# Attention with a gated position bias: near key blocks transposed, far key blocks computed transposed by a second score matmul

### Which function is being tuned?

```python
buckets = _relative_position_bucket(N, N)          # 80 buckets; constant beyond a distance of under 200
pos_bias = jnp.transpose(rel_embed[buckets], (2, 0, 1))
proj = (ghs @ gru_W.T + gru_b).reshape(B, H, N, 2, 4).sum(-1)
gates = jax.nn.sigmoid(proj)
gate_a, gate_b = (gates[..., 0:1], gates[..., 1:2])
gate_out = gate_a * (gate_b * gru_const - 1.0) + 2.0
gated_bias = gate_out * pos_bias[None]             # the gate is one number per query
scores = jnp.einsum('bhid,bhjd->bhij', q, k) * scale + gated_bias
attn = jax.nn.softmax(scores, axis=-1)
out = jnp.einsum('bhij,bhjd->bhid', attn, v)
```

### What does the change do?

The functions of the attention are written anew, with the steps unrolled in place of the loops. A step still makes the full scores, adds the bias and takes the maximum over 1024 keys, in place in PSUM. The exponential now reads only the near key blocks (at most two blocks from the query's: 3 to 5 of 8, 4.25 on average) and no longer sums; these are turned and copied out. The far blocks are made by a second score matmul with the operands exchanged, so that keys lie on the partitions; the negated maximum of each query goes into three more rows of that contraction (120 to 122), by way of a transpose, a split in three and two transfers through DRAM, once in 16 steps. ScalarE takes the exponential of these blocks straight into the operand of the weighing. The sums come from a column of ones in the values; their reciprocals go through DRAM too, once in 16 steps. In a step of TensorE the order is: turn, weigh, far scores, next scores. There are three bias buffers in place of four. Below are the new functions; those that they replace are shown above, and only added lines are kept.

```diff
--- before.py
+++ after.py
...
+    ind[24:27] = 1
...
+    neg_d = dram("neg_d", [2, 3, 16, P], BF16)
+    rc_d = dram("rc_d", [2, 4, N // 2], F32)
...
+NU = HQ * B
+NR = 16
+NH = 2 * NU
+NX = NH * NR
+NEAR_A = (((0, 1), (0, 1), (0, 1, 2), (1, 2, 3)), ((4, 5, 6), (4, 5, 6), (4, 5), (5, 6)))
+NEAR_B = (((2,), (2, 3), (3, 4), (5, 4)), ((2, 3), (7, 3), (6, 7), (7,)))
+NEAR_AV = (((1, 0, 4), (2, 0, 2), (2, 2, 2), (0, 0, 3), (3, 1, 3), (4, 2, 2), (5, 3, 1)),
+           ((6, 0, 4), (5, 0, 2), (5, 2, 2), (7, 1, 3), (4, 0, 3), (3, 0, 2), (2, 0, 1)))
+FAR = ((((6, 0, 4),), ((7, 0, 4),), ((5, 0, 3), (3, 0, 1)), ((4, 0, 2), (0, 3, 1))),
+       (((1, 0, 4),), ((0, 0, 4),), ((2, 1, 3), (4, 3, 1)), ((3, 2, 2), (7, 0, 1))))
+NF = 4 * len(FAR[0])
+FAR_AV = (((0, 6, 0, 2, 0), (0, 6, 2, 2, 2), (1, 7, 0, 2, 0), (1, 7, 2, 2, 2), (2, 5, 0, 3, 0), (2, 3, 0, 1, 3), (3, 4, 0, 2, 0), (3, 0, 3, 1, 2)),
+          ((0, 1, 0, 2, 0), (0, 1, 2, 2, 2), (1, 0, 0, 2, 0), (1, 0, 2, 2, 2), (2, 2, 1, 3, 0), (2, 4, 3, 1, 3), (3, 3, 2, 2, 0), (3, 7, 0, 1, 2)))
+NEAR_N = len(NEAR_AV[0])
+AV_N = NEAR_N + len(FAR_AV[0])
+FAR_AT, AV_AT, RAW_AT, INV_AT, END_AT = 6, 10, 25, 29, 35
+assert REACH <= 2 * P and NF == NR and AV_N < NR
...
+def place(s, j, c):
+    if s == 0:
+        return 4 * j + c if j < 4 else 14 + c if j == 4 else 3
+    return 4 * (j - 4) + c if j >= 4 else 16 + c if j == 3 else 3
...
+def attend(nc, a, q_d, k_d, far_d, v_d, gate_d, slab_d, neg_d, rc_d, ot_d, ident, xg_d, acc_d, fill, filled):
+    NG, NFB = 3, 3
...
+        probs = [sb(f"probs{k}", [P, 5 * P]) for k in range(2)]
+        near_t = [sb(f"near_t{k}", [P, 4, 18, P]) for k in range(2)]
+        far_t = [sb(f"far_t{k}", [P, 4, 512]) for k in range(NFB)]
+        negm = [sb(f"negm{k}", [P, NR]) for k in range(2)]
+        nparts = sb("nparts", [NR, 3, P], BF16)
+        raw = sb("raw", [P, 512])
+        pa = es.enter_context(nc.psum_tensor("pa", [P, 4, P], F32))
+        pb = es.enter_context(nc.psum_tensor("pb", [P, 4, P], F32))
+        fb = es.enter_context(nc.psum_tensor("fb", [P, 512], F32))
+        po = es.enter_context(nc.psum_tensor("po", [P, 512], F32))
...
+        def where(x):
+            return x // 32, x // NR, x % NR
+        def due(x, at):
+            return x // NR - 1 - at // NR if x % NR == at % NR and 0 <= x // NR - 1 - at // NR < NH else None
+        def block_of(x):
+            return x // 4 % NI, x % 4
...
+            def place_neg(h):
+                k, s = h // 2 % 2, h % 2
+                sp.wait_ge(neg_split, h + 1)
+                sp.dma_start(neg_d[h % 2].rearrange("c r n -> r c n"), nparts[:]).then_inc(neg_out, 16)
+                sp.wait_ge(neg_out, (h + 1) * 16)
+                sp.dma_start(qs[k][120:123, :, s * 512:(s + 1) * 512], neg_d[h % 2].rearrange("c (h i) n -> c h (i n)", h=4)).then_inc(neg_in, 16)
+            def sums_out(h):
+                sp.wait_ge(raw_done, h + 1)
+                for hh in range(4):
+                    sp.dma_start(sums[32 * hh:32 * hh + 32, :], raw[32 * hh + D:32 * hh + D + 1, :].rearrange("p (q r) -> p q r", r=NR)).then_inc(sums_in, 16)
+            def recips_out(h):
+                sp.wait_ge(recip_done, h + 1)
+                sp.dma_start(rc_d[h % 2].rearrange("h (q r) -> (h q) r", r=NR), rsum[:]).then_inc(rc_out, 16)
+            def recips_in(h):
+                sp.wait_ge(rc_out, (h + 1) * 16)
+                if h >= 1:
+                    sp.wait_ge(ot_done, h)
+                for hh in range(4):
+                    sp.dma_start(rcb[32 * hh:32 * hh + 32, :], rc_d[h % 2, hh:hh + 1, :].to_broadcast([32, 512])).then_inc(rcb_in, 16)
+            def store(h):
+                g, b, s = h // 2 // B, h // 2 % B, h % 2
+                sp.wait_ge(ot_done, h + 1)
+                sp.dma_start(ot_d[g, b, :, s * 512:(s + 1) * 512], ot[h % 2][:]).then_inc(ot_stored[h % 2], 16)
...
+            for x in range(NX + NR + END_AT + 2):
+                u, h, r = where(x)
+                if due(x, 2) is not None:
+                    place_neg(due(x, 2))
+                if due(x, END_AT + 1) is not None:
+                    store(due(x, END_AT + 1))
+                if x % 32 == 22 and 2 <= u + 1 < NU:
+                    load_qk(u + 1)
+                if x % 32 == 26 and 2 <= u + 1 < NU:
+                    load_v(u + 1)
+                if x % (B * 32) == B * 32 - 2 and x // (B * 32) + 1 < HQ:
+                    load_slab(x // (B * 32) + 1)
+                if due(x, RAW_AT + 1) is not None:
+                    sums_out(due(x, RAW_AT + 1))
+                if due(x, INV_AT + 1) is not None:
+                    recips_out(due(x, INV_AT + 1))
+                if due(x, INV_AT + 3) is not None:
+                    recips_in(due(x, INV_AT + 3))
+                if x % 64 == 40 and x < NX:
+                    row = x // 64 * (FILL * RT)
+                    sp.dma_start(xg_d[row:row + FILL * RT, :].rearrange("(n p k) e -> p n (k e)", p=P, k=2),
+                                 fill[:].rearrange("p (o e) -> p o e", o=1).to_broadcast([P, FILL, 2 * XW])).then_inc(filled, 16)
...
+            def gated(x):
+                u, h, r = where(x)
+                i, hh = block_of(x)
+                if x % 32 == 0:
+                    pool.wait_ge(qk_in[u % 2], (u // 2 + 1) * QK)
+                if x % (B * 32) == 0:
+                    pool.wait_ge(slab_in, (u // B + 1) * 16)
+                if x >= NG:
+                    pool.wait_ge(max_done, x - NG + 1)
+                pool.tensor_scalar(gbias[x % NG][:, SIDE:SIDE + BAND], slab[:, hh, :], gs[u % 2][:, i, hh:hh + 1], 1.0,
+                                   ALU.mult, ALU.mult).then_inc(gbias_done, 1)
+            def split_neg(h):
+                pool.wait_ge(neg_read, h + 1)
+                if h >= 1:
+                    pool.wait_ge(neg_out, h * 16)
+                pool.tensor_copy(nparts[:, 0, :], nfull[:]).then_inc(neg_step, 1)
+                pool.wait_ge(neg_step, 3 * h + 1)
+                pool.tensor_tensor(nrest[:], nfull[:], nparts[:, 0, :], ALU.subtract).then_inc(neg_step, 1)
+                pool.wait_ge(neg_step, 3 * h + 2)
+                pool.tensor_copy(nparts[:, 1, :], nrest[:]).then_inc(neg_step, 1)
+                pool.wait_ge(neg_step, 3 * h + 3)
+                pool.tensor_tensor(nparts[:, 2, :], nrest[:], nparts[:, 1, :], ALU.subtract).then_inc(neg_split, 1)
+            for x in range(NX + NR):
+                if x < NX:
+                    gated(x)
+                if x >= NR and x % NR == NG:
+                    split_neg(x // NR - 1)
...
+            pe.wait_ge(consts_set, 8)
+            def scores(x):
+                u, h, r = where(x)
+                i, hh = block_of(x)
+                if x % 32 == 0:
+                    pe.wait_ge(qk_in[u % 2], (u // 2 + 1) * QK)
+                if x >= 2:
+                    pe.wait_ge(near_done, x - 1)
+                for c in range(2):
+                    mm = pe.matmul(sc[:, x % 2, c * 512:(c + 1) * 512], qs[u % 2][0:120, hh, i * P:(i + 1) * P],
+                                   ks[u % 2][0:120, hh, c * 512:(c + 1) * 512], start=True, stop=True)
+                mm.then_inc(scores_done, 1)
+            def turn(x):
+                u, h, r = where(x)
+                i, hh = block_of(x)
+                lo = max(i - 2, 0)
+                pe.wait_ge(near_done, x + 1)
+                if x >= 1:
+                    pe.wait_ge(copied_a, x)
+                for c, j in enumerate(NEAR_A[h % 2][i % 4]):
+                    mm = pe.transpose(pa[:, c, :], probs[x % 2][:, (j - lo) * P:(j - lo + 1) * P], ident[:])
+                mm.then_inc(turned_a, 1)
+                if x >= 1:
+                    pe.wait_ge(copied_b, x)
+                if r == 0 and h >= 1:
+                    pe.wait_ge(neg_read, h)
+                if r == NR - 1:
+                    turn_neg(h)
+                for c, j in enumerate(NEAR_B[h % 2][i % 4]):
+                    mm = pe.transpose(pb[:, c, :], probs[x % 2][:, (j - lo) * P:(j - lo + 1) * P], ident[:])
+                mm.then_inc(turned_b, 1)
+            def turn_neg(h):
+                pe.wait_ge(max_done, (h + 1) * NR)
+                pe.transpose(pb[0:NR, 2, :], negm[h % 2][:], ident[:]).then_inc(neg_turned, 1)
+            def far(h, t):
+                s, f, hh, k = h % 2, t // 4, t % 4, h // 2 % 2
+                if t == 0:
+                    pe.wait_ge(neg_in, (h + 1) * 16)
+                if h * NF + t >= 1:
+                    pe.wait_ge(far_exp, h * NF + t)
+                c = 0
+                for j, q, n in FAR[s][f]:
+                    i = 4 * s + q
+                    mm = pe.matmul(fb[:, c:c + n * P], ks[k][0:123, hh, j * P:(j + 1) * P], qs[k][0:123, hh, i * P:(i + n) * P],
+                                   start=True, stop=True)
+                    c += n * P
+                mm.then_inc(far_done, 1)
+            def weigh(h, m):
+                s, k = h % 2, h // 2 % 2
```

(237 more changed lines are left out.)

112 lines of the change are left out of this document (2 added, 110 removed).

### Where does the old version spend its time?

The page is one execution under the profiler, slowest core; times in us unless marked ns, Lnnn a source line. Parts: engine busy times, 40 slices in busy tenths (PEclk is TensorE's granted clock), DMA queues, the critical chain, the costliest instruction groups (busy, mean ns, idle before and its releaser), DMA issues. The chain is left out here.

```text
span 3985.9 us, 97040 instructions
## 1 busy us (share of the span) xinstructions
PE 3528.6 (89%) x33340; PEld 2767.0 (69%) x33716; DVE 2416.5 (61%) x5455; ACT 2382.9 (60%) x4590; POOL 1226.2 (31%) x1533
## 2 busy tenths in 40 slices
PE   7994998999989989989899899766199999999993
PEld 4553776767767767767677677655188888888882
DVE  5665998888988989888899889445211111111115
ACT  4553998989989989989899899211032222222221
POOL 3332332323323323333233233033522222222221
PEclk9996999999999999999999999877599999999996
DMA  6665142523332423333413222643256566656666
GB/s 202 210 222 100 31 97 41 96 54 48 68 70 31 97 41 56 82 46 82 70 31 82 56 38 66 183 147 116 101 191 194 194 194 194 195 194 194 194 192 209
DMA packets 245374, 468.98 MB, mean 118 GB/s; under 512 B 35714, under 2 KB 141060, under 8 KB 226434
## 3 DMA queue, kind: packets, MB, share of 16 engines
q1 hardware_dynamic: 202626, 393.04, 37.0%
q0 software_dynamic: 26880, 35.87, 4.3%
q10 hardware_dynamic: 15360, 33.56, 2.4%
HBM read 309.87 MB, written 152.58 MB: 116 GB/s over the span
## 5 line engine op out<-in xcount | busy, mean ns | idle before, releaser
L635 DVE CUSTOM_DVE_ANT_0 sc<-sc,gbias 128x1024 f32<-128x1024 f32 x1024 | 1261.6, 1233 | 273.6 <-issue 197.5
L688 ACT ACTIVATE probs<-sc,negm 128x1024 f32<-128x1024 f32 x1024 | 1142.8, 1116 | 186.9 <-DVE negm L635 185.2
L544 POOL TENSOR_SCALAR gbias<-slab_a,gs 128x484 f32<-128x484 f32 x1024 | 687.4, 672 | 1484.0 <-DVE negm L635 1453.5
L577 PEld LDWEIGHTS pt<-ident,probs 128*128 128x128 f32 x8192 | 968.7, 142 | 204.2 <-issue 11.7
L577 PE MATMUL pt<-ident,probs 128*128 128x128 f32 x8192 | 1074.1, 274 | 1.1 <-issue 0.9
L699 ACT ACTIVATE pts<-pt 128x512 f32<-128x512 f32 x1280 | 734.3, 595 | 10.7 <-PE pt L577 10.4
L1193 ACT ACTIVATE f_hid<-f_ph,f_w_up 128x256 f32<-128x256 f32 x576 | 273.3, 474 | 721.1 <-PE f_ph L1154 721.1
L559 PE MATMUL sc<-ks,qs 128*128 128x512 bf16 x1672 | 544.4, 390 | 161.1 <-issue 69.3
L595 PE MATMUL pop<-pts,vs 128*32 128x128 f32 x16384 | 603.2, 277 | 18.1 <-DVE pts L645 6.4
L645 DVE COPY pts<-pt 128x512 f32<-128x512 f32 x768 | 525.6, 684 | 9.0 <-PE pt L577 8.9
L1154 PE MATMUL f_ph<-f_xt,f_w_up 128*128 128x256 f32 x2304 | 511.2, 380 | 5.6 <-DMA f_w_up<-in_w_up 5.0
(11 more groups left out here) (155 smaller groups left out, 2306.6 us busy)
## 6 DMA issues: line engine op xcount, KB each, us to landing
f_w_down<-in_w_down SPq DMA_DIRECT2D x72, 1152.0 KB, 5.3
f_w_up<-in_w_up SPq DMA_DIRECT2D x72, 1028.0 KB, 7.8
xg_d<-fill SPq DMA_DIRECT2D x16, 1820.0 KB, 17.4
ks<-k_d SPq DMA_DIRECT2D x192, 128.0 KB
qs<-q_d SPq DMA_DIRECT2D x192, 128.0 KB
f_xin<-xg_d SPq DMA_DIRECT2D x72, 260.0 KB, 5.1
v_d<-vt SPq DMA_DIRECT2D x16, 1024.0 KB, 6.3
vs<-v_d SPq DMA_DIRECT2D x32, 512.0 KB
```

The source lines that it names most:

```text
L544: pool.tensor_scalar(gbias[r % 4][:, SIDE:SIDE + BAND], slab[:, r % 4, :], gs[k % 2][:, r // 4, r % 4:r % 4 + 1], 1.0, ALU.mult, ALU.mult) ...
L577: mm = pe.transpose(pt[:, bank(k, r, half), j, :], probs[:, r % 2, jj * P:(jj + 1) * P], ident[:])
L635: dve.tensor_tensor_reduce(sc[:, r % 2, :], sc[:, r % 2, :], gbias[r % 4][:, w:w + N], -1.0, 3.0e38, ALU.add, ALU.min, negm[:, r % 4:r % 4 ...
L688: act.activation(probs[:, r % 2, :], sc[:, r % 2, :], ACT.Exp, bias=negm[:, r % 4:r % 4 + 1], scale=-1.0, accum_out=sums[:, i % 2, hh:hh + ...
```

### How long did it take before?

| What | Value |
| --- | --- |
| time, median of 3 runs (lowest to highest) | 3993.25 us (3992.0 to 3993.89) |
| the profiled execution: its time | 3987.73 us |
| the profiled execution: its span | 3985.9 us |
| busy over the span: TensorE, VectorE, ScalarE, GpSimd | 3528.6, 2416.5, 2382.9, 1226.2 us |
| the reduction with the bias (L635), 1024 times | 1261.6 us, 1233 ns each |
| the exponential (L688), 1024 times | 1142.8 us, 1116 ns each |
| the transposes (L577), 8192 | 1074.1 us busy |

### What did the forecast say?

TensorE bound the attention, others close behind; after the change, the order of operations would. Steps of 1.88 us for 2.11 save 236 us, against some 25 us of drain and 20 us of stalls: 3800 us, range 3680 to 3950.

### Did it help?

Change in run time: +1.7%.

The changed kernel takes 4058.98 us (median of 8 runs, 4051.21 to 4068.88) against 3992.28 us for the kernel before (8 runs, 3985.23 to 3995.54). The ratio is 1.0169, with a 95% interval from 1.0155 to 1.0183: it is slower by 67 us. The profiled executions have spans of 4049.9 and 3985.9 us, 64 us apart.

The account below looks back on a forecast made before the run.

Parts of the forecast that it names:

- stalls where the transfers of sums and maxima queue behind the large fills: In the attention, a cost set against the expected gain: small transfers waiting behind large fills, some 20 us.
- The step was forecast at 1.88 us: One attention step, expected at about 1.88 us, 0.23 less than 2.11; over 1024 steps 236 us.
- the 3800 forecast: Whole kernel: 3800 us, range 3680 to 3950, with 0.84 for faster and 0.04 for within 0.2%.
- The terms under the step: Attention, per step: TensorE about 1.74 us, VectorE about 1.75, ScalarE near 1.6.
- 0.49 us off for 3.75 transposes: TensorE in an attention step: 3.75 of 8 transposes removed, at 0.131 us each, saving 0.49 us.
- 0.53 us of scores: TensorE's score matmuls in a step of the kernel before: about 0.53 us of its 1.98 us.
- The near exponential: ScalarE in an attention step: exponential of the near key blocks, 0.63 us.
- the chain from one reduction to the second next: Attention: reduction, near exponential, far exponential, far scores, next scores and handovers in sequence bind the pace, 3.7 us per two steps.
- 0.6 us of handovers: Attention: passing work between the operations of that sequence, some 0.6 us of the 3.7 us for two steps.
- The longer drain: A cost set against the expected gain: a longer drain, some 25 us.
- The slower side: Attention: single far bank and DRAM transfers hold TensorE up each step, 2.2 us a step, near 4110 us; slower given 0.12.

### Why was the prediction wrong?

**What decided it.** The kernel became slower because VectorE now takes the reciprocals of the softmax sums ahead of the next step's reduction in its program, and waits there for the small transfer that brings the sums; in 30 of 62 turns this lands late, beside 2.2 MB of loads for the next unit (the next 32 steps): 201.5 us of waiting within the steps, and 63.5 us more while TensorE and the scores get going again at the lower clock. With the reciprocals and the final product put four steps later and nothing else changed, these waits went and the kernel took 3849.12 us in place of 4058.98; with the later units' loads left out instead, it took 3802.87 us. The kernel before carried the same loads, but turned the reciprocals of its sums with a transpose on TensorE, and none of VectorE's waits in its attention was for a DMA (197.5 us were "issue", 32.4 for scores, 27.3 for the bias, 30.7 for copies and the turned reciprocals).

**The step that failed.** The prediction had "stalls where the transfers of sums and maxima queue behind the large fills (some 20 us)". The stall was seen and sized ten times too small: 201.5 us for the sums alone, and no row stood behind the 20. It was put down to the wrong neighbour too. The fills (1.8 MB each, 16 of them) landed in 7.2 us, and the sums that did not meet the loads landed in 1.7 to 2.2 us, so the fills held them up nowhere; the maxima kept the far scores waiting for 0.9 us in all. It was the loads of queries, keys, gates and values, once in 32 steps. Much of it could have been read from the program: these loads are let go by the last far scores of a half unit (step 21 of 32), the sums are copied out of PSUM at step 25 and their reciprocals are due at step 29, some 7.5 us later at 1.88 us a step, while 2.2 MB at the 123 GB/s that the engines reached here take about 18 us, an estimate that fits the trace: in the stall shown, the DMA engines are busy from about 1475.5 to 1493.5 us.

**What held, in part by luck.** The step was forecast at 1.88 us; with the loads left out it was 1.888, and with them and the later reciprocals 1.932. That the kernel without the loads also took 3802.87 us, next to the 3800 forecast, confirms no forecast, since it leaves out work. The terms under the step were off both ways. TensorE was to fall from 1.98 to 1.74 us a step and was busy 483.84/500 x 1.888 = 1.83: the prediction took 0.49 us off for 3.75 transposes, at the 0.131 us that each took among eight in a row, but the 4.25 that are left, in shorter groups, kept TensorE busy 0.80 us a step there, where that rate gives 0.56. (Its 0.53 us of scores came from a row with 772 of the 948 matmuls that 474 steps hold; the pair takes 0.60 us in the changed kernel.) VectorE was busy 1.59 us a step (forecast 1.75) and ScalarE 1.52 (forecast near 1.6); these shares count overlapping operations once, which the forecast's sums do not. The near exponential by itself took 0.72 us, not 0.63. That the chain from one reduction to the second next sets the pace agrees in its sum, 3.7 us for two steps against 3.78, of which 0.6 us of handovers came from no row; and TensorE is busy 97% of that stretch, so no run tells the two apart. The longer drain was forecast at 25 us and is 30.1 us.

**The slower side.** It was described as the far bank (the one PSUM bank for the far scores) and the transfers through DRAM holding TensorE in each step, at 2.2 us a step. The average step did come to 2.13 us, but not in that way, and that the numbers are near is luck: TensorE's matmuls waited 36.9 us in all for the far bank (37.5 without the loads, at 1.888 us a step), and the loss fell on one step in 32, in pieces of 6.7 us, on VectorE. Sharing it out over the steps hid that two constants would remove it.

**What stayed after the wait was gone.** Of the 265 us (201.5 + 63.5), 210 came back in the time with the later reciprocals. The loads then showed at the next place, the gates: VectorE's waits for the bias rose from 41.6 to 122.5 us, and the remaining 46 us, between 3849 and the 3803 us without loads, are about what the loads together still cost.

### What carries over to other kernels?

A small transfer that an in-order engine waits for is priced by how long it takes to land while the largest loads are in flight, not by its landing when the DMA engines are free: here 10 us against 1.8. Its reader belongs as many steps later as that takes (here four more steps were enough, at no cost in work). Another queue did not help here: the transfer landed as late from it, and issuing it cost ScalarE 2.4 us each time. When busy times fall on most engines and the time does not, look for a group with little work and much idle time ahead of it.

### What was not expected of the hardware?

A stall of about 6 us cost more than its length: TensorE's granted clock went from 1.00 to 0.50 with it, a pair of score matmuls took 1.06 us in place of 0.60, and VectorE waited up to 2.5 us more. From 500 to 2250 us the mean clock was 0.95; with the stalls gone it was 1.00. Four transfers of 2 KB each, in pieces of 64 bytes, landed in 1.8 us with the engines free and in 9.1 to 12.0 us beside the loads, from SyncE's queue and from ScalarE's alike. And the loads, with all 16 engines full, moved 123 GB/s, while the weights of the experts, later in the same kernel, came at 193 GB/s with a DMA share of 0.60.
